# Gates, first norm, projections and graph layer as one program in the attention block

## The edit

The three programs after the attention are put into the attention's own block as one program, `tail_programs`, which each engine enters when its attention work is done. In one loop over the eight chunks it runs the gates of chunk c, turns the cells, sums and centres chunk c-1, turns and projects chunk c-2, and makes g of chunk c-3. Both cells now share four PSUM banks. The roots of the first norm are made chunk by chunk on GpSimd from a bit pattern and three Newton steps (15 small operations for each chunk), those of the second norm on VectorE in the same way (12 small operations), except for the last chunk, whose roots stay on ScalarE. The adjacency of the graph layer comes in 1 MB pieces into a ring of eleven, and is loaded once the attention's memory is free; the filter of a piece is made in the gates' loop from chunk 1 (VectorE) and 2 (ScalarE) on. All weights are loaded at the beginning of the attention. The first four graph pieces are multiplied between the last turns and projections. The last output chunk is computed as two halves of 256 columns, 32 products each, and each half is finished and stored by itself.

```diff
--- before.py
+++ after.py
@@ -847,6 +847,481 @@
...
+G_RING = 11
+G_AT = (G_RING + 1) * PW
+X1T_AT = G_RING * PW
+H2T_AT = X1T_AT + 2 * CW
+NEWTON = 3
...
+ROOT_ON_ACT = NCHUNK - 1
...
+END_PARTS = [(c, 0, CHUNK) for c in range(NCHUNK - 1)] + [(NCHUNK - 1, q, q + CHUNK // 2) for q in range(0, CHUNK, CHUNK // 2)]
+def tail_programs(nc, sem, dram, keep, banks, m):
...
+    def load_in(sp, c):
+        sp.dma_start(x_t[c % 2], dram["x_t"][:, c * CW:(c + 1) * CW]).then_inc(in_loaded[c % 2], 16)
+        sp.dma_start(ns_t[c % 2], dram["ns_t"][:, c * CW:(c + 1) * CW]).then_inc(in_loaded[c % 2], 16)
...
+    def pool_tail(pool):
+        for c in range(NCHUNK):
+            at, (sums, t, v, out) = POOL_STEPS * c, (a[:, rows(c)] for a in (square_sums, newton, var, root))
+            pool.wait_ge(squared, CHUNK * (c + 1))
+            nc.gpsimd.tensor_scalar(t, sums, 1.0 / H, EPS, ALU.mult, ALU.add).then_inc(rooted, 1)
+            nc.gpsimd.tensor_scalar(v, sums, -0.5 / H, -0.5 * EPS, ALU.mult, ALU.add).then_inc(rooted, 1)
+            pool.wait_ge(rooted, at + 2)
+            nc.gpsimd.tensor_scalar(out.bitcast(I32), t.bitcast(I32), -0.5, ROOT_SEED, ALU.mult, ALU.add).then_inc(rooted, 1)
+            for j in range(NEWTON):
+                pool.wait_ge(rooted, at + 4 * j + 3)
+                nc.gpsimd.tensor_tensor(t, out, out, ALU.mult).then_inc(rooted, 1)
+                pool.wait_ge(rooted, at + 4 * j + 4)
+                nc.gpsimd.tensor_tensor(t, t, v, ALU.mult).then_inc(rooted, 1)
+                pool.wait_ge(rooted, at + 4 * j + 5)
+                nc.gpsimd.tensor_scalar(t, t, 1.5, None, ALU.add).then_inc(rooted, 1)
+                pool.wait_ge(rooted, at + 4 * j + 6)
+                nc.gpsimd.tensor_tensor(out, out, t, ALU.mult).then_inc(rooted, 1)
+    def sync_tail(sp):
+        def load_unit(u):
+            c, g = divmod(u, NPIECE)
+            sp.dma_start(piece(u).rearrange("p (k n) -> p k n", n=CW), dram["adj_c"][c, :, g * PIECE:(g + 1) * PIECE, :]
+                         ).then_inc(loaded[u % G_RING], 16)
+        for u in range(G_RING):
+            load_unit(u)
+        for c in range(2, NCHUNK):
+            sp.wait_ge(cells, c - 1)
+            load_in(sp, c)
+        for u in range(G_RING, NPIECES):
+            sp.wait_ge(products, u - G_RING + 1)
+            load_unit(u)
+        for i in range(len(END_PARTS)):
+            sp.wait_ge(finished, i + 1)
+            sp.dma_start(out_rows[:, part_rows(i), :], x1[:, part_rows(i), :]).then_inc(stored, 16)
+        sp.wait_ge(stored, 16 * len(END_PARTS))
+    def scalar_tail(act, es_take_out, es_out):
...
+        def square_x(c):
+            act.wait_ge(centered, 3 * (c + 1))
+            for t in range(c * CHUNK, (c + 1) * CHUNK):
+                if t:
+                    act.wait_ge(squared, t)
+                nc.scalar.activation(squares[:, t % CHUNK, :], x1[:, t, :], ACT.Square, accum_out=square_sums[:, t:t + 1]).then_inc(squared, 1)
...
+        act.wait_ge(bias_step, 8)
+        act.wait_ge(w_loaded, 16 * 8)
+        for c in range(NCHUNK):
+            read_hid("edge", c)
+            read_r("edge", c)
+            if c == 0:
+                es_take_out(NCHUNK - 1)
+            read_z("edge", c)
+            if c >= 2:
+                tanh(c - 2)
+            make_n("edge", c)
+            read_hid("node", c)
+            read_r("node", c)
+            if c >= 1:
+                square_x(c - 1)
+            if c >= 2:
+                copy_x(c - 2)
+            read_z("node", c)
+            make_n("node", c)
+            if c >= 3:
+                copy_g(c - 3)
+            if c >= 2:
+                make_h2(c - 2)
+        copy_g(NCHUNK - 3)
+        copy_x(NCHUNK - 2)
+        tanh(NCHUNK - 2)
+        square_x(NCHUNK - 1)
+        make_h2(NCHUNK - 2)
+        tanh(NCHUNK - 1)
+        copy_x(NCHUNK - 1)
+        copy_g(NCHUNK - 2)
+        tanh(NCHUNK)
+        make_h2(NCHUNK - 1)
+        tanh(NCHUNK + 1)
+        copy_g(NCHUNK - 1)
+        for u in range(NCHUNK + 2, NPIECES):
+            tanh(u)
+            c, g = divmod(u, NPIECE)
+            if c and g == 2:
+                relu(c - 1)
+            if c and g == 4:
+                square_y(c - 1)
+        for i in range(NCHUNK - 1, len(END_PARTS)):
+            relu(i)
+            square_y(i)
+            if i >= ROOT_ON_ACT:
+                act.wait_ge(var_made, i - ROOT_ON_ACT + 1)
+                nc.scalar.activation(root2[:, part_rows(i)], var2[:, part_rows(i)], ACT.Sqrt).then_inc(end_root, 1)
+    def vector_tail(dve):
...
+        def finish_x(c):
+            dve.wait_ge(rooted, POOL_STEPS * (c + 1))
+            nc.vector.tensor_tensor(x1[:, rows(c), :], x1[:, rows(c), :], root[:, rows(c)].unsqueeze(2).broadcast_to([P, CHUNK, H]),
+                                    ALU.mult).then_inc(x_done, 1)
+        def square_a(u):
+            dve.wait_ge(loaded[u % G_RING], 16 * (u // G_RING + 1))
+            nc.vector.scalar_tensor_tensor(piece(u), piece(u), 0.0, piece(u), ALU.max, ALU.mult).then_inc(squared_a, 1)
...
+        def finish_y(i):
+            tiles = part_rows(i)
+            dve.wait_ge(squared2, tiles.stop)
+            if i < ROOT_ON_ACT:
+                t, v, out, at = newton2[:, tiles], var2[:, tiles], root2[:, tiles], ROOT_STEPS * i
+                nc.vector.tensor_scalar(t, square_sums2[:, tiles], 1.0 / H, EPS, ALU.mult, ALU.add).then_inc(rooted2, 1)
+                nc.vector.tensor_scalar(v, square_sums2[:, tiles], -0.5 / H, -0.5 * EPS, ALU.mult, ALU.add).then_inc(rooted2, 1)
+                dve.wait_ge(rooted2, at + 2)
+                nc.vector.tensor_scalar(out.bitcast(I32), t.bitcast(I32), -0.5, ROOT_SEED, ALU.mult, ALU.add).then_inc(rooted2, 1)
+                for j in range(NEWTON):
+                    dve.wait_ge(rooted2, at + 3 * j + 3)
+                    nc.vector.tensor_tensor(t, out, out, ALU.mult).then_inc(rooted2, 1)
+                    dve.wait_ge(rooted2, at + 3 * j + 4)
+                    nc.vector.tensor_tensor(t, t, v, ALU.mult).then_inc(rooted2, 1)
+                    dve.wait_ge(rooted2, at + 3 * j + 5)
+                    nc.vector.scalar_tensor_tensor(out, t, 1.5, out, ALU.add, ALU.mult).then_inc(rooted2, 1)
+                dve.wait_ge(rooted2, ROOT_STEPS * (i + 1))
+            else:
+                nc.vector.tensor_scalar(var2[:, tiles], square_sums2[:, tiles], 1.0 / H, EPS, ALU.mult, ALU.add).then_inc(var_made, 1)
+                dve.wait_ge(end_root, 2 * (i - ROOT_ON_ACT) + 1)
+                nc.vector.reciprocal(root2[:, tiles], root2[:, tiles]).then_inc(end_root, 1)
+                dve.wait_ge(end_root, 2 * (i - ROOT_ON_ACT) + 2)
+            nc.vector.tensor_tensor(x1[:, tiles, :], x1[:, tiles, :], root2[:, tiles].unsqueeze(2).broadcast_to([P, tiles.stop - tiles.start, H]),
+                                    ALU.mult).then_inc(finished, 1)
+        for c in range(NCHUNK):
+            pre_n("edge", c)
+            if c:
+                make_y(c - 1)
+                center(c - 1, x1[:, rows(c - 1), :], mean[:, rows(c - 1)], centered)
+            make_cell("edge", c)
+            pre_n("node", c)
+            make_cell("node", c)
+            add_cells(c)
+            if c:
+                finish_x(c - 1)
+                square_a(c - 1)
+        make_y(NCHUNK - 1)
+        center(NCHUNK - 1, x1[:, rows(NCHUNK - 1), :], mean[:, rows(NCHUNK - 1)], centered)
+        square_a(NCHUNK - 1)
+        finish_x(NCHUNK - 1)
+        for u in range(NCHUNK, NPIECES):
+            square_a(u)
+            c, g = divmod(u, NPIECE)
+            if c and g == 5:
+                add_x1(c - 1)
+            if c and g == 7:
+                finish_y(c - 1)
+        for i in range(NCHUNK - 1, len(END_PARTS)):
+            add_x1(i)
+            finish_y(i)
...
+    def tensor_tail(pe, combine, es_out):
+        def gate(k, g, c):
+            other, before = ("node", c) if k == "edge" else ("edge", c + 1)
+            if before:
+                if g == "in_n":
+                    pe.wait_ge(pre_step[other], 2 * before)
+                else:
+                    pe.wait_ge(gates_read[other], 3 * before - 2 + ("hid_n", "r", "z").index(g))
+            at = {"r": 0, "z": H, "in_n": 2 * H, "hid_n": 2 * H}[g]
...
+        def graph(u, i, q=0, end=CHUNK):
+            c, g = divmod(u, NPIECE)
+            if c == 0:
+                pe.wait_ge(copied, g + 1)
+            pe.wait_ge(filtered, u + 1)
+            if g == 0 and c == 0:
+                pe.wait_ge(gates_read["node"], 3 * NCHUNK)
+                pe.wait_ge(pre_step["node"], 2 * NCHUNK)
+            if g == 0 and i >= len(f_ps):
+                pe.wait_ge(relu_done, i - len(f_ps) + 1)
+            for j in range(PIECE):
+                k = g * PIECE + j
+                mm = nc.tensor.matmul(f_ps[i % len(f_ps)][:, q * P:end * P], g_all[:, k, :], piece(u)[:, j * CW + q * P:j * CW + end * P],
```

(120 more changed lines are left out.)

182 lines of the change are left out of this document (added).

## The computation

```python
# layer 0, after node_support (adjacency @ x) and edge_support (attention)
edge_output = _gru_cell(node_support, h, edge_Wih, edge_Whh, ...)
node_output = _gru_cell(edge_support, h, node_Wih, node_Whh, ...)
l0 = de[:, None] * edge_output + dn[:, None] * node_output
x = _layernorm(x + l0)
# layer 1
filt = tanh(adj * adj) * (adj > 0)
h2 = tanh(x @ W_proj + b_proj)
feat = relu(filt @ (h2 @ W_gcn) + b_gcn)
out = _layernorm(x + feat)

def _gru_cell(x, hstate, Wih, Whh, bih, bhh):
    r = sigmoid(ir + hr); z = sigmoid(iz + hz); n = tanh(inn + r * hn)
    return (1.0 - z) * n + z * hstate
```

## Where the time went without the edit

| what | us |
|---|---|
| median of 3 runs | 1422.21 (1421.19 to 1424.98) |
| the profiled execution: its time / its span | 1421.86 / 1419.2 |
| last attention matmul ends | 1026.05 |
| first gate matmul starts | 1040.15 |
| first graph matmul starts | 1179.98 |
| last graph matmul ends | 1405.64 |
| from there: ReLU, turn, sum, centring, squares, root, scaling, end of that scaling | 1412.57 |
| TensorE busy | 1348.7 (95% of the span) |
| VectorE busy | 1017.8 (72%) |
| ScalarE busy | 954.7 (67%) |
| mean granted TensorE clock | 0.976 |

### Profiler output for the unedited kernel

The page is one execution under the profiler, slowest core; times in us unless marked ns, Lnnn a source line. Parts: engine busy times, 40 slices in busy tenths (PEclk is TensorE's granted clock), DMA queues, the critical chain, the costliest instruction groups (busy, mean ns, idle before and its releaser), DMA issues. The chain is left out here.

```text
span 1419.2 us, 11276 instructions
## 1 busy us (share of the span) xinstructions
PE 1348.7 (95%) x3652; PEld 614.4 (43%) x3652; DVE 1017.8 (72%) x1216; ACT 954.7 (67%) x1048; POOL 46.6 (3%) x68
## 2 busy tenths in 40 slices
PE   6999999899999999999999999999979967999996
PEld 3544444355444444444444444444434343444442
DVE  2244333526699998999989999998748859466772
ACT  4455455317788988888898888988525545565563
POOL 0000000000010000100100101001000000000000
PEclk9899999999999999999999999999989978999998
DMA  9688888133324232233323324221071009888822
GB/s 364 246 274 278 279 273 294 68 107 136 128 96 156 90 136 102 105 134 109 143 89 124 129 89 163 89 89 60 0 303 45 30 4 366 304 304 305 298 80 61
DMA packets 55025, 228.81 MB, mean 161 GB/s; under 512 B 9976, under 2 KB 17336, under 8 KB 37432
## 3 DMA queue, kind: packets, MB, share of 16 engines
q1 hardware_dynamic: 52400, 225.55, 44.8%
q10 hardware_dynamic: 2568, 2.58, 0.5%
HBM read 223.82 MB, written 4.29 MB: 161 GB/s over the span
## 5 line engine op out<-in xcount | busy, mean ns | idle before, releaser
L1199 PE MATMUL t_y_ps<-mask,x_sb 128*128 128x512 f32 x1536 | 663.0, 592 | 0.3 <-DVE mask L1120 0.3
L1120 DVE TENSOR_TENSOR mask<-mask 128x1536 f32<-128x1536 f32 x256 | 450.3, 1760 | 2.0 <-ACT mask L1004 2.0
L1199 PEld LDWEIGHTS t_y_ps<-mask,x_sb 128*128 128x128 f32 x1536 | 290.1, 190 | 364.1 <-issue 342.9
L1004 ACT ACTIVATE mask<-mask,ones 128x1536 f32<-128x1536 f32 x256 | 399.7, 1562 | 0.0
L997 ACT ACTIVATE mask<-mask,pieces 128x512 f32<-128x512 f32 x352 | 241.3, 712 | 31.7 <-PE t_y_ps L1199 28.5
L380 PE MATMUL ns_ps<-pieces,x_sb 128*128 128x512 f32 x512 | 231.8, 607 | 11.0 <-DMA pieces<-in_adj_c 11.0
L1770 PE MATMUL p_ff_ps<-mask,p_g_all 128*128 128x512 f32 x512 | 223.7, 598 | 9.1 <-ACT mask L1709 9.1
L1106 DVE TENSOR_SCALAR mask<-mask,e_cols 128x512 f32<-128x512 f32 x416 | 189.0, 488 | 57.2 <-PE t_y_ps L1199 45.3
L380 PEld LDWEIGHTS ns_ps<-pieces,x_sb 128*128 128x128 f32 x512 | 96.7, 194 | 133.9 <-issue 131.9
L1770 PEld LDWEIGHTS p_ff_ps<-mask,p_g_all 128*128 128x128 f32 x512 | 97.6, 192 | 129.5 <-issue 120.3
L1709 ACT ACTIVATE mask<-mask 128x4096 f32<-128x4096 f32 x32 | 114.8, 3611 | 57.5 <-DVE mask L1666 57.5
(11 more groups left out here) (178 smaller groups left out, 631.9 us busy)
## 6 DMA issues: line engine op xcount, KB each, us to landing
pieces<-in_adj_c SPq DMA_DIRECT2D x64, 1024.0 KB, 5.0
mask<-in_adj_c SPq DMA_DIRECT2D x64, 1024.0 KB, 4.9
mask<-in_adj_t SPq DMA_DIRECT2D x32, 2048.0 KB, 8.6
mask<-scratch_shifts SPq DMA_DIRECT2D x8, 1536.0 KB, 8.1
mask<-in_x_t SPq DMA_DIRECT2D x1, 2048.0 KB, 16.5
scratch_ns_t<-ns_sb ACTq DMA_DIRECT2D x8, 256.0 KB, 5.8
p_g_x_t<-in_x_t SPq DMA_DIRECT2D x8, 256.0 KB, 2.8
p_g_ns_t<-scratch_ns_t SPq DMA_DIRECT2D x8, 256.0 KB, 3.2
```

The source lines that it names most:

```text
L1004: nc.scalar.activation(t, t, ACT.Exp, bias=ones[:, :], scale=-1.0).then_inc(exped, 1)
L1120: nc.vector.tensor_tensor(term(n), term(n), a, ALU.mult).then_inc(terms, 1)
L1199: mm = nc.tensor.matmul(y_ps[c % 2][h][:, :], x_sb[:, k, :], term(n)[:, h, :], start=k == 0, stop=k == NB - 1)
```

## On the chip

Change in run time: -1.4%.

The changed kernel takes 1402.2 us in the median of 4 runs (1401.36 to 1403.56), the kernel before 1421.7 us beside it. The ratio is 0.9864, with a 95% interval of 0.9845 to 0.9882: 19.4 us or 1.4% faster. The profiled execution has a span of 1401.1 us against 1419.2.

What follows compares the result with a forecast made beforehand. TensorE was taken to bound the kernel: first graph product near 1153 instead of 1180, then 228 and 4 us, last product near 1384 instead of 1405, end 3 us shorter; 24 us less, 1398 us, range 1384 to 1412.

Steps and rivals of the forecast that it cites:

- TensorE's work stays, its holes at the meetings go: After the attention, at the norm's start and before the graph layer: TensorE's waits (7.5 us after the attention) go, matmuls stay.
- Chunk 0's gates start near 1026 and are through by 1045; seven chunks of 16 us bring the first product to about 1153: Gates' loop: about 16 us per chunk, set by VectorE and its wait for GpSimd; first graph product 1153 against 1180.
- The turn of 11.3 us of the kernel before: Gates' loop before the change: VectorE does about 9.2 us of work in a chunk of 11.3 us.
- GpSimd's 15 steps of 0.3 to 0.6 us, 5 to 9 us a root, most of it hidden: First norm's roots on GpSimd: 15 dependent steps, 5 to 9 us, mostly hidden behind the node gates.
- From the first product (1153 forecast, 1155.24 measured) to the last 228 us and 4 us of waits: Graph layer: 228 us of products and leftovers, 4 us of waits for the last chunk's root; last product ends near 1384.
- The last chunk in halves: 3 us for more weight loads, 3 us back at the end: Last output chunk: a second set of weight loads costs about 3 us; the half-sized end saves another 3 us.
- The feared slower case: GpSimd's roots: steps over 1 us, chain of 15 us or more unhidden, chunk 22 us or more, about 1440 us; slower 0.05.

## Afterwards

### Why the prediction was right, and where it was off

**The main cause.** The kernel is bound by TensorE, and the change filled holes of it. Neither its own work nor the other engines' got shorter: TensorE is busy for 1350.3 us against 1348.7, VectorE for 1027.7 against 1017.8. From the attention's last scaling to the first graph product it is 128.5 us against 153.8. Of these 25.3 us, 14.3 lie between the attention and the first gate matmul, and 36.1 between the last sum of cells and the first product (3.6 us against 39.7); the loop over the gates, which now holds the norm, the projections and the filter too, gave 25.1 back (125.2 us against 100.1). Behind the first product 7.0 us were lost, since projections and waits now stand there too, which leaves 18.3 us in the profiles (19.4 in the medians).

The first hole was at the attention's end, where TensorE waited 7.5 us for weights and inputs that were asked for too late. With these loads alone put back behind the attention the kernel took 1411.55 us instead of 1402.2. The second place is the chain of steps that ends in the last g. With the first four graph pieces alone multiplied after the last g instead of between the last turns and projections TensorE waited 7.99 us for the last scaling instead of 1.63, and the kernel took 1412.17 us. With both put back and the last chunk whole it took 1420.52 us, against 1423.37 for the kernel before (ratio 0.9970 to 1.0003): no gain is shown any more, so these places carry as much as the whole gain, and the rest of the change nets to about nothing.

That rest isn't small in its parts. The kernel before had two more waits of TensorE ahead of the graph layer, 7.80 us at the norm's start, for the last weight load and the first scaling, which ended at about the same time, and 9.1 us for the first filtered group, whose filter was begun only when the norm's block had ended (a line of its timeline, and one of its page):

```profile
1149.93 1.97 PE L1561 MATMUL p_x_ps<-ident,x_sb 128*128 128x128 f32 x8 [7.80 <-DMA p_b_proj<-in_b_proj]
```
```profile
L1770 PE MATMUL p_ff_ps<-mask,p_g_all 128*128 128x512 f32 x512 | 223.7, 598 | 9.1 <-ACT mask L1709 9.1
```

Both are gone in the changed kernel, and with the three parts put back too. No run brings them back alone. In the profile with the three parts put back the loop takes 25.0 us more than before, the way from it to the first product 17.4 us less, and the first gate matmul comes 6.6 us sooner behind the attention, so the rest cancels by size and not because it does nothing.

**The forecast of 24 us less (1398 us) against 19.4 measured (1402.2).** The sign, the mechanism and the order of size were right. Some of the closeness is luck, since misses in both directions cancelled. The terms:

- *TensorE's work stays, its holes at the meetings go.* Right in the main. In the two stretches of 10 us from 1130 on it was busy for 6.11 us before and for 16.85 after; from 1170 to 1180 for 0.94 and 10.00. A smaller hole stays, with TensorE busy for 24.25 of the 30 us from 1140 on and a clock of 0.59 from 1150 to 1160.
- *Chunk 0's gates start near 1026 and are through by 1045; seven chunks of 16 us bring the first product to about 1153.* The start was right (1026.46), and chunk 0's cells were summed at 1044.02. The sum as it stands gives 1157, not 1153; 1155.24 was measured. But the chunks were not of 16 us. From one sum of cells to the next it took 11.2 us for chunk 1, which holds no norm yet, 20.9 for chunk 2, and then 15.24 for each, 108.3 instead of 112 in all. (The turn of 11.3 us of the kernel before, from which the forecast went, is 11.9 in its trace.) So the hit on the first product is in part luck: a short chunk and a slightly faster pace made up for a term that the sum put at nothing, the transfer queue. The inputs of chunk 2 were asked for at 1044.42, behind eleven 1 MB pieces issued from 1026.66 on, and landed 13.3 us later. TensorE waited 7.5 us for them, and its clock was at 0.69 of full speed in the 9 us behind the hole; the turn that began there took 16.5 us instead of 15.24. With the pieces asked for in parts and the inputs between them that turn took 15.2 us, the kernel took 1398.16 us, and it was 5.8 us less from the attention's end to the output. That is the largest term that the sum left out. The Trainium skill, DMA: Bandwidth & Descriptors, section Queues, rings and completion order, says that the descriptors of one queue are consumed in ring order on each DMA engine; the trace agrees, with 13.3 us for a 256 KB load whose kind takes 4.0 us in the median, and with 12.1 MB moved from 1026 to 1057, about what was asked for up to and with this load.
- *GpSimd's 15 steps of 0.3 to 0.6 us, 5 to 9 us a root, most of it hidden.* Right in size: 6.5 us a root in the loop. But the part that isn't hidden is not small. It is 1.24 us a turn, in the engine that sets the pace, and 4.09 us behind the loop. With one Newton step instead of three (a less exact root) the loop's turn fell to 13.91 us and the kernel took 1392.86 us. So the root's last eight steps cost about 9 us in the times, half as much as the whole change gained.
- *From the first product (1153 forecast, 1155.24 measured) to the last 228 us and 4 us of waits.* It was 235.05 us. Of the 4 us, TensorE waited 1.63 for the last chunk's scaling (VectorE had waited 4.09 for its root); another 2.51 us are a wait in the last chunk, told next. The other 230.9 us are 2.9 more than forecast: the first eight passes (two stand in the trace for each product) took 5.04 us instead of 3.60 at a low clock, and the rest wasn't taken apart. So the last product ended at 1390.29, where the forecast said 1384 (its own terms give 1385).
- *The last chunk in halves: 3 us for more weight loads, 3 us back at the end.* Both terms were mis-sized, and they cancel as forecast. The end got shorter by 2.4 us, from 6.93 to 4.56 us behind the last product. The second set of weight loads cost only 0.8 us: 32 passes of 256 columns take 7.07 us, 0.221 us each, so the chunk's 128 passes take 28.3 us instead of 27.5. The larger cost was another: the first half goes through the chunk's eight pieces in 14.1 us of products, while VectorE needs eight times 2.28 us, or 18.2, to square them, and TensorE waits 2.51 us for the filter. In the trace this wait ends with the tanh of the sixth piece, which stood on ScalarE behind the squares of the chunk before, and these had waited 2.61 us for VectorE. How much of it is the faster pace and how much this order was not run apart. With the last chunk whole this wait is gone, and the kernel took 1402.76 us, the same.

**The feared slower case** (a GpSimd step of over 1 us, a turn of 22 us, 1440 us) did not come: a step takes 0.20 us alone and up to 0.69 us beside VectorE.

**What stays open.** Why the norm inside the gates' loop doesn't pay by itself was not taken apart. With both holes back, the stretch from the first gate matmul to the first graph product is 7.6 us longer than before (147.4 against 139.8). That holds GpSimd's waits, VectorE's added work and the four shared banks together, less the two waits that are gone. No run takes the filter out of the gates' loop. Whether the queue's 5.8 us and the roots' 10.6 us add up in one kernel was not run.

### What to carry to other kernels

When a busy engine has holes at block boundaries, list each hole with its releaser and ask for each by itself what fills it: an earlier load fills the one, independent products laid between the steps of a dependent chain the other. A prefetch and a small load that is needed soon don't belong in one queue in that order; ask for the prefetch in parts. Splitting the last piece of work to shorten the final chain also doubles the speed at which its inputs are eaten, so look at who makes them.

### What was not expected of the hardware

GpSimd's small operations (4 elements a partition) show two durations. In the changed kernel's loop the same instruction takes 0.20 us at 1102.60, while VectorE runs an operation with one operand in PSUM, and 0.69 us at 1103.75, where it starts 0.05 us after a VectorE operation with both operands in SBUF and ends 0.05 us after it. The one at 1104.53 takes 0.65 us and ends 0.07 us after VectorE's next such operation. The Trainium skill, GPSIMD Engine Reference, section Specifications, says that GpSimd shares its SBUF interfaces with VectorE and is in contention with VectorE's instructions that have two SBUF inputs. The trace agrees: 0.20 against 0.65 to 0.69 us. The four steps of one Newton turn took 2.94 us beside VectorE's operations with both operands in SBUF (from 1103.75), and 1.07 us from 1106.76 on, with VectorE idle. So a chain of small steps on GpSimd took nearly the time of the VectorE operations that it ran beside.

The halved products of 256 columns take 0.221 us a pass, and 512 columns 0.430 us: at this size the weight load stays hidden, 0.19 us beside a pass of 0.22.
